# Fewer fillers ahead of layer 0's attention, two splits of the middle stage one step ahead, and the last half head finished inside the last stage

## The diff under test

Three places are touched. (1) Ahead of layer 0's attention TensorE issues 10 fillers in place of 20; layer 1 keeps 20. (2) In the middle stage the split of tiles 2 and 3 (`a_part` on ScalarE, `a_rest` on VectorE) is issued one step of the loop earlier. (3) The attention of layer 1 ends with the drain of three of the last four groups done; the fourth drain and the other steps of the last half head go into `mlp`, behind the splits that the first layer waits for, with the weight splits 2 to 4 among them and the last steps behind the first and second layer of chunk 0. The 8 fillers at the head of `mlp` go; those between the transposes write to bank 2 in place of bank 7.

```diff
@@ attention, vector
-                for group in range(2):
-                    drain(UNITS * H - 1, 1, group, 1)
-                dve.wait_ge(group_free, NG * UNITS * H + NG)
+                drain(UNITS * H - 1, 1, 0, 1)
+                dve.wait_ge(group_free, NG * UNITS * H + NG - 1)
@@ attention, tensor
-            keep_warm(nc, ps[:, 7, :], ident, 20)
+            keep_warm(nc, ps[:, 7, :], ident, 10 if mean is None else 20)
@@ middle, scalar
             for s in range(1, NT + 4):
-                if s < NT:
+                if s == 1 or s > 3 and s < NT:
                     a_part(s)
+                if s <= 2:
+                    a_part(s + 1)
                 if 3 <= s < NT + 3:
                     h_part(s - 3)
@@ middle, vector
-                if s < NT:
+                if s == 1 or s > 3 and s < NT:
                     a_rest(s)
...
                 if s - 1 < NT:
                     add_bias(s - 1)
+                if s <= 2:
+                    a_rest(s + 1)
                 if s >= 3:
                     h_rest(s - 3)
@@ mlp, scalar
-            act.wait_ge(tail, 7)
-            act.activation(sums[:, its, D1 + 1:2 * D1], sums[:, its, 0:D], ACT.Exp).then_inc(exp_ready, 1)
-            run(enc, hidden, lambda it: None)
+            def hidden_and_tail(c, n):
+                hidden(c, n)
+                if (c, n) == (0, 1):
+                    act.wait_ge(tail, 8)
+                    act.activation(sums[:, its, D1 + 1:2 * D1], sums[:, its, 0:D], ACT.Exp).then_inc(exp_ready, 1)
+
+            run(enc, hidden_and_tail, lambda it: None)
@@ mlp, vector: the order of the calls, before
-            weights(0); ratio product; enc(0); sum; enc(1); weights(1); reciprocal; mean product
-            one_minus_e product; enc(2); enc(3); scale; add; weights(2..4); min; max into v
-            run(enc, hidden, fourth)
@@ mlp, vector: the order of the calls, after
+            weights(0); enc(0); enc(1); weights(1); enc(2); enc(3)
+            drain of tiles 12 to 15 from banks 4 to 7 (tail 1)
+            weights(2); ratio product; weights(3); sum; weights(4); reciprocal; mean product; one_minus_e product
+            run(enc, hidden_and_tail, fourth)   # scale, add behind hidden(0, 0); min, max into v behind hidden(0, 2)
@@ mlp, tensor
+                if c == 0 and n == 1:
+                    pe.wait_ge(tail, 1)
...
-            keep_warm(nc, ps[:, 7, :], ident, 8)
             for it in range(CT):
                 enc(it)
-                keep_warm(nc, ps[:, 7, :], ident, 3)
+                keep_warm(nc, ps[:, 2, :], ident, 3)
```

More of the change, by code:

```diff
@@ L1516, in _ @@
             weights(0)
+            enc(0)
+            enc(1)
+            weights(1)
+            enc(2)
+            enc(3)
+            nc.vector.tensor_reduce(sums[:, NT - 4:NT, :].rearrange("p k (m d) -> p k m d", m=2),
+                                    ps[:, 4:8, 0:6 * D1].rearrange("p k (m c d) -> p k m d c", c=3, d=D1),
+                                    AX.X, ALU.add).then_inc(tail, 1)
+            weights(2)
+            dve.wait_ge(tail, 1)
             nc.vector.tensor_tensor(sums[:, its, D1:2 * D1], sums[:, its, D1:2 * D1],
                                     ratio[:, its, LAST:H].to_broadcast([P, nt, D1]), ALU.mult).then_inc(tail, 1)
-            enc(0)
-            dve.wait_ge(tail, 1)
+            weights(3)
+            dve.wait_ge(tail, 2)
             nc.vector.tensor_tensor(sums[:, its, 0:D1], sums[:, its, 0:D1], sums[:, its, D1:2 * D1], ALU.add).then_inc(tail, 1)
-            enc(1)
-            weights(1)
-            dve.wait_ge(tail, 2)
+            weights(4)
+            dve.wait_ge(tail, 3)
             nc.vector.reciprocal(sums[:, its, D1:D1 + 1], sums[:, its, D:D1]).then_inc(tail, 1)
@@ L1528, in _ @@
                                     e_col[:, its].unsqueeze(2).to_broadcast([P, nt, D]), ALU.mult).then_inc(tail, 1)
-            dve.wait_ge(tail, 4)
+            dve.wait_ge(tail, 5)
             nc.vector.tensor_tensor(sums[:, its, D1:D1 + 1], sums[:, its, D1:D1 + 1],
                                     one_minus_e[:, its].unsqueeze(2), ALU.mult).then_inc(tail, 1)
[L1532 to L1546, removed]
@@ L1547, in _, with hidden_and_tail @@
-            run(enc, hidden, fourth)
+            def hidden_and_tail(c, n):
+                hidden(c, n)
+                if (c, n) == (0, 0):
+                    dve.wait_ge(tail, 6)
+                    nc.vector.tensor_tensor(sums[:, its, 0:D], sums[:, its, 0:D],
+                                            sums[:, its, D1:D1 + 1].to_broadcast([P, nt, D]), ALU.mult).then_inc(tail, 1)
+                    dve.wait_ge(tail, 7)
+                    nc.vector.tensor_tensor(sums[:, its, 0:D], sums[:, its, 0:D], sums[:, its, D1 + 1:2 * D1], ALU.add).then_inc(tail, 1)
+                if (c, n) == (0, 2):
+                    dve.wait_ge(exp_ready, 1)
+                    nc.vector.tensor_scalar(sums[:, its, D1 + 1:2 * D1], sums[:, its, D1 + 1:2 * D1], 1.0, -1.0, ALU.min,
+                                            ALU.add).then_inc(tail, 1)
+                    dve.wait_ge(tail, 9)
+                    nc.vector.tensor_tensor(v[:, its, LAST * D:H * D], sums[:, its, 0:D], sums[:, its, D1 + 1:2 * D1],
+                                            ALU.max).then_inc(v_ready, 1)
```

## What the kernel has to compute

```python
h = relu(layernorm(x))
x = x + L0(h, adj)      # 16 heads of 32
h = relu(layernorm(x))
x = x + L1(h, adj)      # 8 heads of 64, then the perceptron

# in each layer, for every head:
e = leaky_relu(score1[:, :, None] + score2[:, None, :], 0.2)
attn = softmax(where(adj, e, very_negative))
hidden = attn @ values
# L0: elu(hidden @ W_out + b_out)
# L1: out = relu(elu(hidden) @ W1.T + b1); out = relu(out @ W2.T + b2)
#     out = relu(out @ W3.T + b3); out = out @ W4.T + b4
```

## Where the time went without the edit

| quantity | value |
|---|---|
| median of 3 executions | 1088.02 us (1085.83 to 1091.85) |
| the profiled execution's own time | 1084.15 us |
| its span in the profile | 1082.0 us |
| PE busy / DVE busy / ACT busy | 1047.3 / 937.7 / 803.1 us |
| attention of layer 0: 8192 products of 128x99 and their kind (L627, L628) | about 97 to 503 us of the span |
| granted TensorE clock, 88 to 92, 92 to 95, 95 to 98 us | 0.54, 0.50, 0.97 |
| ACT compare of one tile in layer 0 (L269) | 1989 ns mean |
| PE busy, 518 to 524 us and 524 to 530 us | 3.84 and 4.58 of 6 us |
| DVE busy, 512 to 518, 518 to 524, 524 to 530 us | 5.97, 5.18, 5.50 of 6 us |

### Its profile

One profiled execution on the slowest core, in us unless ns is written; L12 is line 12 of the kernel. 1 busy time (PEld: TensorE's weight loads), 2 busy tenths in 40 slices (PEclk: granted clock), 3 DMA queues, 4 the chain that ended last, 5 costly groups with the idle time before them and its releaser, 6 DMA issues. The chain is left out here.

```text
span 1082.0 us, 32103 instructions
## 1 busy us (share of the span) xinstructions
PE 1047.3 (97%) x14146; PEld 1017.8 (94%) x14146; DVE 937.7 (87%) x1115; ACT 803.1 (74%) x735; POOL 85.9 (8%) x108
## 2 busy tenths in 40 slices
PE   8998999999999999999899989999999999999797
PEld 8888999999999999999799889999999999999685
DVE  4878999999999999997977669889898898986666
ACT  4667999999999999993333379596696966962553
POOL 1110011111111111100022310000000000000000
PEclk9998999999999999999999999999999999999999
DMA  9844111111111111101222111010100001000412
GB/s 364 320 174 164 41 41 42 42 41 41 42 58 63 42 41 41 41 3 32 88 88 71 48 43 40 2 40 2 41 33 9 40 1 41 26 16 21 156 59 98
DMA packets 20799, 70.19 MB, mean 65 GB/s; under 512 B 1856, under 2 KB 2496, under 8 KB 15680
## 3 DMA queue, kind: packets, MB, share of 16 engines
q1 hardware_dynamic: 20000, 67.12, 17.0%
q10 hardware_dynamic: 672, 1.11, 0.3%
HBM read 59.64 MB, written 8.59 MB: 63 GB/s over the span
## 5 line engine op out<-in xcount | busy, mean ns | idle before, releaser
L627 PE MATMUL ps<-a0parts,a0t_buf 128*128 128x99 bf16 (+1 forms) x4096 | 402.0, 213 | 2.6 <-DVE sums L418 0.9
L269 ACT ACTIVATE a0t_buf<-s,a0shift 128x2048 int8<-128x2048 f32 x207 | 393.7, 1989 | 2.7 <-ACT a0shift L252 2.5
L627 PEld LDWEIGHTS ps<-a0parts,a0t_buf 128*128 128x128 fp8e4 x4096 | 379.1, 96 | 4.5 <-issue 4.5
L627 PE MATMUL ps<-a1parts,a1t_buf 128*128 128x195 bf16 x2048 | 361.9, 250 | 0.3 <-issue 0.3
L628 PE MATMUL ps<-a1parts,a1u_buf 128*128 128x195 bf16 x2048 | 361.9, 249 | 0.0
L628 PE MATMUL ps<-a0parts,a0u_buf 128*128 128x99 bf16 x3584 | 332.2, 207 | 0.0
L628 PEld LDWEIGHTS ps<-a0parts,a0u_buf 128*128 128x128 fp8e4 x3584 | 329.9, 96 | 0.0
L269 ACT ACTIVATE a1t_buf<-s,a1shift 128x1024 int8<-128x1024 f32 x253 | 264.7, 1135 | 1.3 <-ACT a1shift L255 1.2
L627 PEld LDWEIGHTS ps<-a1parts,a1t_buf 128*128 128x128 fp8e4 x2048 | 197.0, 96 | 0.4 <-issue 0.4
L628 PEld LDWEIGHTS ps<-a1parts,a1u_buf 128*128 128x128 fp8e4 x2048 | 196.8, 96 | 0.0
L385 DVE TENSOR_TENSOR a0t_buf<-a0t_buf,mask 128x2048 uint16<-128x2048 uint16 x128 | 155.2, 1213 | 1.0 <-DVEq L342 0.2
(11 more groups left out here) (191 smaller groups left out, 1327.2 us busy)
## 6 DMA issues: line engine op xcount, KB each, us to landing
s<-s_rows SPq DMA_DIRECT2D x22, 1024.0 KB, 4.7
t_adj<-in_adj_t SPq DMA_DIRECT2D x16, 1024.0 KB, 6.7
t_xs<-in_x SPq DMA_DIRECT2D x16, 256.0 KB, 4.5
m_xs<-in_x SPq DMA_DIRECT2D x16, 256.0 KB, 2.8
x<-m_xs SPq DMA_DIRECT2D x16, 256.0 KB, 2.0
mask<-x SPq DMA_DIRECT2D x4, 1024.0 KB, 9.4
out<-mask SPq DMA_DIRECT2D x8, 512.0 KB, 2.8
t_wt<-in_wt_seq ACTq DMA_DIRECT2D x1, 1024.0 KB, 8.1
```

The costliest lines, as they stand in the source:

```text
L269: act.activation(t_buf[:, half, jt, :].bitcast(i8), s1[:, b, half * QN:(half + 1) * QN], ACT.Sign if mean is not None else ACT.Identity, b ...
L627: nc.tensor.matmul(out_t, t_tile, t_values, start=(jt == 0 and first_in_bank), stop=False)
```

## On the chip

Change in run time: -0.46%.

The changed kernel takes 1081.99 us (median of 6 executions, 1080.42 to 1082.84) against 1088.38 us (1085.83 to 1091.85, 6 executions) for the kernel before. The ratio is 0.9954, with a 95% interval of 0.9935 to 0.9973: 5.0 us of 1088.38, between 2.9 and 7.1. The profiled execution took 1080.42 us, with a span of 1078.2 us.

A forecast was written before the change was run, and what follows sets the result against it. TensorE, busy for 97% of the span, was held to wait or run fillers at the three heads touched; cuts there shift everything behind. Gains of 3.8, 2.5 and 0.7 sum to 7.0 us: 1081.0 us, range 1076.5 to 1085.5.

The forecast's parts named there:

- 3.8 us for the last stage: Head of the last stage: with the drain moved, the first layer starts 4.2 us earlier, at about 1007.3; 3.8 us taken.
- 2.5 for the middle: Middle stage: TensorE's 4.1 us of waits for the split of tiles 2 and 3 shrink; 2.5 us taken.
- 0.7 for layer 0's head: Layer 0's head: ten fillers end near 94.6 us, but TensorE then waits; of 2.4 us, 0.7 taken.
- the moved steps fit beside the first layer: Last stage: drain, three weight splits and half a dozen small products, about 6.5 us, fit beside 24 products of 0.234 us.
- the mechanism: Middle stage: tile 2's split comes some 3.3 us earlier, but part of TensorE's 4.1 us wait reappears.
- The step that failed: Middle stage: VectorE nearly full, first layer-norm tile hardly earlier, so part of the 4.1 us wait reappears; 2.5 us taken.
- The clock rival: Layer 0's head: clock stays low with fewer fillers, costing 12.7 us, time 1093.7 us; slower by over 0.5% given 0.04.

## Review

### Why the prediction was right, and where it was not

The forecast was 1081.0 us (1076.5 to 1085.5), and 1081.99 us was measured. It was the sum of three gains, 3.8 us for the last stage, 2.5 for the middle and 0.7 for layer 0's head, 7.0 in all. By the traces they are 4.2, 0.75 (with the granted clock at 1.00 through the middle stage) and nothing: 4.95 us, beside the 5.0 us that the ratio of 0.9954 gives. The interval of the ratio, 2.9 to 7.1 us, holds as well the 3.4 us that are left of the sum where the clock falls in the middle stage. So only the last stage's term came close, and that the time came within 1 us is luck in part: 2 us too much was forecast, and the medians differ by 6.4 us, 1.4 more than the ratio gives. The first transform, which the change does not touch, can make such a difference, as its end varies by 5.2 us in the eight traces, one of each kernel run.

**The cause is the last stage.** With its edit alone the kernel took 1083.03 us, a ratio of 0.9953, which is all that the whole change has. The prediction said that the stage would start at about 1002.0 us and the first layer at about 1007.3, that is 0.8 and 6.1 us after the attention's last product; they start 0.58 and 5.94 us after it. From the last product to the first layer it had been 10.36 us. With the 8 fillers put back it is 7.76, and with the drain put back 7.97, so the drain ahead of the join was worth 2.03 us and the fillers 1.82. The 0.57 that are left are put down to the order of VectorE's steps: from the last transposes to the first layer it was 2.58 us and is 2.02. The prediction also said that the moved steps fit beside the first layer; of the 4.42 us only 0.22 are given back behind it (70.42 to 70.64 us from the first layer to the end). The term was 3.8 us and measured 4.20: the way to the first layer became 4.42 us shorter where 4.2 was forecast, and 0.22 is given back where 0.4 was allowed.

**The middle stage: the mechanism was seen, the size was not.** The prediction said that the 4.1 us of TensorE's waits for the split of tiles 2 and 3 would partly reappear, and took 2.5 us, which allows 1.6 for that. The step that failed is this size: 3.1 us reappeared, 0.5 for a split, 0.6 for the first layer-norm tile, and 2.0 for its low half. The split of tile 2 now stands on VectorE ahead of the residual of tile 0, so the layer norm of that tile ends later, not earlier. Its low half, `m_h`, starts 19.92 us into the stage where it was 19.35. In the kernel before, in a stage that starts at 507.15:

```profile
526.50 0.68 DVE L1214 SCALAR_TENSOR_TENSOR m_h<-ps,m_h 128x512 fp32r<-128x512 f32 x1
...
529.03 0.37 PE L686 MATMUL ps<-m_w,m_h 128*128 128x272 f32 x1
```

In the changed kernel, in a stage that starts at 506.79:

```profile
515.58 0.68 DVE L1209 TENSOR_TENSOR m_a<-ps,m_a 128x512 fp32r<-128x512 f32 x1
...
516.98 0.69 DVE L1233 SCALAR_TENSOR_TENSOR m_z<-m_e,m_z 128x512 f32<-128x512 f32 x1
...
520.33 0.55 DVE L1224 TENSOR_SCALAR m_xn<-m_xs,m_mv,m_rstd 128x512 f32<-128x512 f32 x1 [0.68 <-POOL m_rstd L1129]
...
522.13 0.58 ACT L1153 ACTIVATE m_h<-ps 128x512 fp32r<-128x512 f32 x1
...
526.71 0.68 DVE L1215 SCALAR_TENSOR_TENSOR m_h<-ps,m_h 128x512 fp32r<-128x512 f32 x1
...
527.93 0.37 PE L685 MATMUL ps<-m_w,m_h 128*128 128x272 f32 x1
```

These are the moved split (L1209), the residual behind it, the layer norm, the high half on ScalarE (L1153), the low half that TensorE waits for (L1215), and the start of the first scored product, the one of layer 1's transform. The high half is ready at 522.71 us, 4.0 us before VectorE begins the low half: in VectorE's order the low half stands behind the layer norm of the next tile, and that place, which the edit left as it was, is what now holds TensorE up (no run moved it). The first scored product had come behind the output product of tile 3, 21.88 us into the stage; now it comes right behind the low half, 21.14 us in, and that 0.74 us is the whole gain: with the middle edit alone, and the granted clock at 1.00, the stage was 0.75 us shorter.

**The clock rival came true in another place.** The prediction named a clock that stays low at layer 0's head as the way to a slower kernel. There it rose in time: it was 0.65 in the window of 94 to 95 us, in which the first products began, and 1.00 from 95 us on. The number of fillers did not set it: it was at 0.50 for 6.8 us around them in six of the eight traces, with 10 and with 20, and at 1.00 all through in two, one with 10 and one with 20. But in the changed kernel's trace it fell in the middle stage, after the new 2.0 us wait, and the first scored product took 4.61 us in place of 3.11. In that execution the middle edit lost 0.77 us where it gains 0.75 at the full clock. Three other kernels with the same edit and the same unfilled wait showed no fall there, so the fall is not a fixed price of the edit. Whether the edit gains or loses over many executions stays open: the whole change takes 0.9954 of the time before and the change without this edit 0.9961, and the intervals overlap nearly whole.

**Layer 0's head brought nothing.** The prediction said that TensorE would start 2.4 us earlier and keep 0.7. Two kernels that differ only in the 10 fillers started their products 2.08 us apart, counted from ScalarE's first compare, and reached the end of that stage 416.10 and 416.08 us in. A third, with 20 fillers at the full clock, started them 3.63 us after the compare, as early as 10 fillers at the lower clock let it, and reached the end 416.01 us in. At the other end of the first head, VectorE's first drain starts 33.22 us after that compare before the change and 33.21 after it. ScalarE's compares and VectorE's mask work, which the fillers do not touch, run nearly without idle time through that head (31.97 and 30.95 of the 32 us from 92 to 124 us); TensorE's lead turns into waits, of which the trace lists 0.6, 0.4 and 0.7 us in and just behind that head, where the kernel before has none.

### What to carry to other kernels

Work that stands between a stage's last product and a join, or ahead of the first operation behind it, is worth its full length where the next stage's chain starts there: look for a drain or a filler in that place first. A wait that is taken from an engine is worth only as much as the next thing that the engine waits for allows, so follow the chain one step further, and see whether the moved operation now stands ahead of that. And a lead given to the engine that is not the pace-setter of a stage is gone by its end.

### What the runs showed of the hardware

In the middle and the last stage and at the head of layer 1 the granted clock falls to 0.50 for some 3.4 us, at or within 1.2 us behind a TensorE wait of one to three microseconds, in some traces and not in others, with the same code in that place. The middle stage's new 2.0 us wait was followed by a fall in one of the four kernels that had it unfilled, the 2.6 us wait of its old order in two of three, the 2.13 us wait near the end of the last stage in three of eight traces, and the 1.26 us wait ahead of layer 1's attention met one in one of eight (the kernel before, at 631 us). Up to 80 us, in the first transform, the clock was at 0.50 for nothing, 3.4, 6.8 or 10.2 us in eight traces of the same code, and the transform ended the later the longer it was there, from 88.99 to 94.20 us. The Trainium skill's page "TensorE: Matmul & The Clock Gate" (Part 1: The HAM clock gate) says that the gate's watch runs freely and does not start with the kernel, so that the count of slow products differs from run to run; the traces agree, as far as one in four, two in three, three in eight and one in eight show it.

What a fall costs depends on where it lands: about 1.5 us on the first scored product or in the last stage, where TensorE is the limit, and nothing in the old order of the middle stage, where TensorE waits again behind the slowed product: from the stage's first transpose to VectorE's first compare of layer 1 it was 124.65 and 124.66 us with the fall there, and 124.64 without. At the head of layer 1 it cost nothing either: from that compare to the attention's last product it was 369.43 us with the fall and 369.42 or 369.43 without.
